# An embedding bag on one core: table chunks cut into bf16 parts in pieces of 224 elements

## The diff under test

Every chunk is cut in pieces of 224 elements: four each of `cut_rest` and `cut_low` for a whole chunk, two each for a half. They stand behind single groups of one-hots: `cut_rest` behind groups 0, 1 and 2 (two pieces behind group 0 for a whole chunk), `cut_low` behind groups 3, 4 and 5 in the same way. For a half chunk the groups are 0, 1 and 3, 4. Which chunk is cut in which stage stays.

```diff
+PIECES = 4
...
-            def cut_rest(f, c, part, parts):
-
-                sl = slice(c * CE + part * CE // parts, c * CE + (part + 1) * CE // parts)
-                if part == 0:
+            def piece_of(c, piece):
+                return slice(c * CE + piece * CE // PIECES, c * CE + (piece + 1) * CE // PIECES)
+
+            def cut_rest(f, c, piece):
+                sl = piece_of(c, piece)
+                if piece == 0:
                     dve.wait_ge(table_in[c], f * 16 + 16)
                 nc.vector.tensor_tensor(table[:, 1, sl], table[:, 0, sl], upper_halves(0)[:, sl],
                                         ALU.subtract).then_inc(rest_done, 1)
                 cuts[0] += 1
-            def cut_low(f, c, part, parts):
-                sl = slice(c * CE + part * CE // parts, c * CE + (part + 1) * CE // parts)
+            def cut_low(f, c, piece):
+                sl = piece_of(c, piece)
                 dve.wait_ge(rest_done, cuts[0])
                 cut = nc.vector.tensor_tensor(table[:, 2, sl], table[:, 1, sl], upper_halves(1)[:, sl], ALU.subtract)
-                if part == parts - 1:
+                if piece == PIECES - 1:
                     cut.then_inc(parts_ready, 1)
+
+            def pieces_behind(i, part, parts):
+
+                n = PIECES // parts
+                return [part * n + q for q in range(n) if q * 3 // n == i % 3]
...
                 for i in range(PER_CHUNK):
                     onehots(f, h, c, i)
-                    if stage in CUTS and i == 1:
-                        cut_rest(f, *CUTS[stage])
-                    if stage in CUTS and i == 4:
-                        cut_low(f, *CUTS[stage])
+                    if stage in CUTS:
+                        table_chunk, part, parts = CUTS[stage]
+                        for piece in pieces_behind(i, part, parts):
+                            (cut_rest if i < 3 else cut_low)(f, table_chunk, piece)
```

## What the kernel has to compute

```python
B, F, V, L, E = (512, 32, 12500, 20, 64)
flat = tables.reshape(F * V, E)
emb = flat[ids + offs]                       # offs = f * V
mask = (jnp.arange(L) < lengths[..., None]).astype(emb.dtype)
pooled = jnp.einsum('bfle,bfl->bfe', emb, mask)
return jnp.nan_to_num(pooled.reshape(B, F * E))
```

## Where the time went without the edit

| | before |
|---|---|
| median of 3 runs | 1072.24 us |
| the profiled execution, its own time | 1069.72 us |
| its span in the trace | 1068.0 us |
| mean granted TensorE clock | 0.987 |
| PE (TensorE matmul) busy | 987.4 us |
| DVE (VectorE) busy | 970.3 us |
| ACT (ScalarE) busy | 984.3 us; before its copies 57.9 us waiting for `pairs` |
| POOL (GpSimd) busy | 819.6 us |
| `cut_rest`, 896 elements, x72 | 1069 ns mean |
| `cut_low`, 896 elements, x72 | 1062 ns mean |
| `cut_rest`, 448 elements, x108 | 583 ns mean |
| `cut_low`, 448 elements, x108 | 600 ns mean |
| VectorE waits of `onehot_p` for `pairs` | 14.8 us |
| chain of waits that ended last | POOL 62%, issue 21%, POOLq 4% |

### Profiler output for the unedited kernel

How to read it: one execution, slowest core, us unless ns; L and a number is a source line. 1 busy time by engine, 2 the same in 40 slices (tenths; PEclk the granted TensorE clock), 3 DMA queues, 4 the chain that set the end, 5 groups by cost and what they waited for, 6 DMA issues and landing times.

```text
span 1068.0 us, 30293 instructions
## 1 busy us (share of the span) xinstructions
PE 987.4 (92%) x10155; PEld 677.2 (63%) x10155; DVE 970.3 (91%) x3014; ACT 984.3 (92%) x1549; POOL 819.6 (77%) x705
## 2 busy tenths in 40 slices
PE   3399999999999999999989999999998989999898
PEld 1166666666666666666656666666665656666567
DVE  9988889899999999999979999998997979989693
ACT  4599999999999999999989999999898999999881
POOL 3877577787787877787777777778777878778783
PEclk9999999999999999999999999999899999999989
DMA  5243233544443444344443526262533435341510
GB/s 212 71 142 102 53 107 86 157 112 118 126 140 116 128 129 125 113 128 145 119 121 94 151 79 190 54 178 65 155 116 99 145 83 158 93 126 28 142 26 18
DMA packets 67936, 121.55 MB, mean 114 GB/s; under 512 B 32689, under 2 KB 34454, under 8 KB 67856
## 3 DMA queue, kind: packets, MB, share of 16 engines
q1 hardware_dynamic: 44640, 99.21, 28.8%
q0 software_dynamic: 22016, 20.93, 9.9%
q10 hardware_dynamic: 1200, 0.67, 0.2%
HBM read 79.67 MB, written 4.80 MB: 79 GB/s over the span
## 4 chain that ended last, share of the span: by engine, by line
POOL 62%; issue 21%; POOLq 4%; PE 2%; ACT 2%; DVE 0%; DMA 0%; ACTq 0%; DVEq 0%
POOL rows L350 55%; POOL out_gathered L360 5%; ACT counts L389 2%; PE sums L420 2%; POOLq L345 2%; POOLq L349 2%; POOL sorted_records L336 1%; PE pairs L410 0%; DMA out_gathered<-gathered,place_now 0%; DVE gathered L644 0%; POOLq L344 0%; POOLq L371 0%; ACTq L110 0%; DVE pooled L624 0%; DVEq L642 0%
## 5 line engine op out<-in xcount | busy, mean ns | idle before, releaser
L389 ACT ACTIVATE counts<-pairs 128x588 fp8e3<-128x588 f32 x1548 | 983.0, 732 | 59.8 <-PE pairs L410 57.9
L350 POOL DMA_INDIRECT rows<-tables,row_now x576 | 685.2, 1190 | 182.6 <-issue 182.6
L420 PE MATMUL sums<-table,counts 128*128 128x192 bf16 x7056 | 737.3, 249 | 0.4 <-ACT counts L389 0.4
L420 PEld LDWEIGHTS sums<-table,counts 128*128 128x128 fp8e3 x7056 | 565.4, 96 | 164.9 <-issue 157.6
L410 PE MATMUL pairs<-onehot_j,onehot_p 64*128 64x294 bf16 x3096 | 348.3, 297 | 67.8 <-DVE onehot_j L582 39.4
L582 DVE TENSOR_SCALAR onehot_j<-ramp,j_of 128x296 bf16<-128x296 f16 x1512 | 409.7, 302 | 0.0
L410 PEld LDWEIGHTS pairs<-onehot_j,onehot_p 64*128 64x128 bf16 x3096 | 111.6, 95 | 213.4 <-DVE onehot_j L582 104.8
L580 DVE TENSOR_TENSOR onehot_p<-ramp,p_of 128x256 bf16<-128x256 f16 x756 | 210.3, 278 | 15.3 <-PE pairs L410 14.8
L644 DVE TENSOR_REDUCE gathered<-rows 128x64 f32<-128x1280 f32 x56 | 132.1, 2360 | 40.3 <-DMA out_gathered<-gathered,place_now 40.2
L596 DVE TENSOR_TENSOR table<-table 128x448 f32<-128x448 f32 (+1 forms) x180 | 140.0, 778 | 19.3 <-DMA table<-tables 19.3
L604 DVE TENSOR_TENSOR table<-table 128x448 f32<-128x448 f32 (+1 forms) x180 | 141.3, 785 | 0.0
(11 more groups left out here) (46 smaller groups left out, 48.3 us busy)
## 6 DMA issues: line engine op xcount, KB each, us to landing
table<-tables SPq DMA_DIRECT2D x126, 448.0 KB
rows<-zeros SPq DMA_DIRECT2D x56, 640.0 KB
rows<-tables,row_now POOLq DMA_INDIRECT x576
out_counted<-pooled SPq DMA_DIRECT2D x18, 128.0 KB
sorted_records<-records,rank POOLq DMA_INDIRECT x56
row_now<-sorted_records SPq DMA_DIRECT2D x56, 10.5 KB
out_gathered<-gathered,place_now POOLq DMA_INDIRECT x56
rows<-lookup_ids SPq DMA_DIRECT2D x1, 731.0 KB, 8.1
```

What stands on the lines that cost most here:

```text
L350: nc.gpsimd.indirect_dma_start(out=rows[:, k, l * E:(l + 1) * E], out_offset=None, in_=table_rows, in_offset=bass.IndirectOffsetOnAxis(ap= ...
L389: nc.scalar.activation(dst, src, ACT.Copy, scale=HALVED, saturate=False).then_inc(counts_saved, 1)
L420: last = nc.tensor.matmul(sums[h][:, k * PARTS * E:(k + 1) * PARTS * E], counts[h][:, j, k * P:(k + 1) * P], parts[:, :, j, :, 1], start=( ...
```

## Forecast, written ahead of the run

Two limits were to meet at 1040 us: ScalarE, with about 32 us of waits to win, and VectorE, 1072 - 55 + 23. Bursts add a little: 1042 us, range 1034 to 1058.

## Timing with the edit

Slower: a run takes 1.5% more time than it did.

The changed kernel took 1088.84 us (median of 10 runs, 1082.49 to 1104.95) against 1072.09 us for the kernel before (1068.07 to 1074.67): a ratio of 1.0149, 95% interval 1.0125 to 1.0174. Measured again later, beside the kernel before on the same chip, it took 1073.98 us against 1074.25: 1.0011, interval 0.9983 to 1.0040. So the change costs between nothing and 1.5%; it was forecast to gain 3%. The ratios compare the mean times of fast executions: one of the ten first ones (1104.95 us, at a granted clock of 0.978 where the others have 0.985 or more) is left out.

The account below looks back on a forecast made before the run.

Parts of the forecast that it names:

- What sets the end: Second half of the kernel before: GpSimd's gathers set the pace; VectorE waits 40.2 us for gathered rows and ScalarE starves behind it.
- Its 32: ScalarE's winnable waits: 57.9 us in all, about 26 us of it in the first 60 us, so about 32 us.
- The step that failed: GpSimd's gathers: shorter cuts hold one up at most about 0.25 us; mean 1.04 to 1.10 us, 50 to 85 us less.
- The second term: VectorE's cuts, 360 becoming 1008: a piece occupies 0.25 to 0.29 us, 272 us in place of about 249, +23 us.
- The rival named: On VectorE, pieces do not overlap neighbours: 0.34 us each, 343 us against 281, about 1079 us; chance of slower 0.05.

## Afterwards

### Why the prediction was wrong

The changed kernel was measured twice, at 1088.84 us and later at 1073.98, and each measurement has a trace; the kernel before stood at 1072.09 and 1074.25 us beside them. "Pieces" are the cuts of 224 elements; in "same pieces, adjacent" the pieces of a cut are put together in the cut's old place.

**What sets the end was read rightly.** The prediction said that GpSimd's gathers set the second half of the kernel before. With one gather per tile that kernel takes 1036.7 us instead of 1073.98: the gathers cost 37 us, where the prediction said 32 of ScalarE's waits and 40 of VectorE's. (Its 32 should have been 34: of the 26 us in which ScalarE was idle in the first 60, 23.9 are waits for `pairs`.)

**The step that failed: "a gather can lose at most about 0.25 us (0.5 where two pieces touch)", so the mean falls to 1.04 to 1.10 us and GpSimd saves 50 to 85 us.** The mean went from 1190 to 1191 ns (1185 in the second trace), and gathers and stores together from 746.6 to 755.3 us (746.1 in the second). This is the main cause of the measured outcome: the gathers and stores that set the end took no less time. The prediction took the hold-up for the rest of one cut and left gathers that begin ahead of a cut at nothing, since the one held gather among its rows began inside one. From the timelines, how many gathers begin where, and what they took beyond 1.00 us each, in all:

| a gather begins | before | changed, first trace | changed, second trace | same pieces, adjacent |
|---|---|---|---|---|
| inside a cut | 257, 92.9 us | 195, 41.7 us | 189, 40.3 us | 176, 52.3 us |
| at most 0.2 us ahead of one | 9, 7.1 us | 90, 57.8 us | 90, 54.3 us | 16, 8.9 us |
| elsewhere | 310, 9.2 us | 291, 10.4 us | 297, 12.2 us | 384, 22.5 us |

Inside the cuts the forecast came true: a gather there loses 0.21 us on the mean instead of 0.36, which saves 51 us. But the gathers that begin just ahead of a cut lose 51 us more. They are 90 instead of 9 and lose 0.64 us each (in each of the two traces one very long gather is 7 us of the sum), more than the 0.30 us of a piece: begun 0.16 us ahead of a pair, one stood through the pair and the one-hot behind it, 1.93 us in all. The pieces stand in 864 places, the cuts before in 360; put back into 360 places, at the same work, only 16 gathers begin just ahead, the mean is 1145 ns, and the kernel takes 1065.0 us. The number of places alone doesn't give the tenfold rise from 9 to 90; what else sets it is open. One-hots alone hold hardly anything up: in the kernel before, the 244 gathers with no cut in the next 1 us took 1.01 us on the mean.

In classes of length, gathers under 1.1 us fell from 353 of 576 to 267, those of 1.1 to 1.4 us rose from 115 to 219, those of 1.4 to 1.85 us fell from 94 to 63, and longer ones rose from 14 to 27.

Span less the busy time of gathers and stores is nearly one number wherever GpSimd ends the chain, which shows that its work sets the time (in the fourth row the two adjacent `cut_low` pieces of a whole chunk stand two groups of one-hots later; in the last all cuts are of 448 elements, spread in the same way):

| kernel | span | gathers and stores | difference |
|---|---|---|---|
| before | 1068.0 | 746.6 | 321.4 |
| changed, first trace | 1079.7 | 755.3 | 324.4 |
| changed, second trace | 1069.8 | 746.1 | 323.7 |
| one pair of pieces moved | 1061.3 | 736.7 | 324.6 |
| pieces of 448 | 1065.8 | 741.9 | 323.9 |

The rise of the first trace, 8.7 us, is less than its three long hold-ups (instructions of 8.16, 6.20 and 3.41 us, 14.8 us more than usual ones); the second trace has one, of 8.18 us. So the two traced executions, of 1081.47 and 1071.56 us, are one kernel with more and with fewer of them. That the medians of 1088.84 and 1073.98 us differ for the same reason is inferred and not shown: no trace is of an execution as slow as 1088.

The Trainium skill, page "SBUF — State Buffer", section "SBUF: two separate sides", says that VectorE and GpSimd share a port pair as an exclusive lock for a whole instruction. VectorE takes it in a two-port mode or, against a GpSimd operation that reads SBUF, with two SBUF inputs; whichever operation starts first keeps it. A cut has two inputs in SBUF, and a gather reads its row numbers there. This case's trace agrees where a gather begins inside a cut (1.54 us instead of 1.00) and where the `rows` reduction, with one input, runs 2.4 us beside gathers of 1.00 us. It does not agree on who starts first: the gather that began 0.16 us ahead of a pair was held all the same (1.93 us), and the measurement decides.

**The second term: a piece occupies "0.25 to 0.29 us, I take 272: +23 us".** It occupies 0.30 us, the median from start to start, so 1008 take 302 us against about 253 (0.99 and 0.51 us for the longer cuts): +49 us. The piece was taken as its 340 ns less the overlap of the long cuts; the profile gives it 382 ns. With one gather per tile in both kernels, the time rose from 1036.7 to 1057.88 us, and 73% of the chain that ended last was then VectorE. So 1042 us could not be reached even with nearly free gathers; the best was about 1058. In the changed kernel this loss lies under GpSimd's, in the second trace only just: VectorE waits there for gathered rows for 4.4 us in all. It shows when GpSimd is relieved: with the same pieces standing together the kernel takes 1065.0 us and VectorE is 78% of the chain.

The Trainium skill, page "Perfetto Trace Analysis", section "Optimizing Scalar/DVE Operations", gives a VectorE operation on SBUF about 60 ns of overhead per instruction. Here the two longer cuts put an element at 1.056 ns ((986 - 513) / 448), which leaves 63 of the piece's 299.4 ns: the trace agrees.

**The rival named was the wrong one.** The prediction's way to a slower time was that pieces do not overlap their neighbours, at 1079 us. VectorE did get slower, by more than I took, but the pieces do overlap their neighbours, by 80 ns, and with one gather per tile they give 1058 us. The slower side was reached through GpSimd, to which the prediction gave no bad case at all.

**What is open.** Why a gather finds no way in for 7 us, though gaps of 0.2 to 0.6 us, filled with one-hots, stand between the pieces, and yet once gets in near a seam between adjacent pieces, isn't settled. The places of the pieces are not the whole of it. Moving one pair left no gather or store over 2.3 us in one trace and lowered the time by 8 us at least, but with all pieces adjacent one gather still took 5.37 us. Nor is it only the rhythm of the gathers: with pieces and one gather per tile, 4 of 56 took 3.50 to 7.79 us. Cuts that need only one input from SBUF, which could tell whether the second input is what stops the gather, were not tried.

### What to carry to other kernels

When another engine can't get in during your instructions, count the meetings as well as their length, and among them those that begin just ahead of your instruction: cutting 360 operations into 1008 in 864 places left the mean hold-up where it was, and the places of the pieces, at equal work, were worth 8 to 23 us. Take the floor of every engine before splitting its work: VectorE was busy 97 us of 100, and pieces with a fixed part of 63 of their 299 ns each raised the time with hardly any gathers by 21 us. Here pieces of 448 gave 1.3%, and pieces of 224 at the same groups nothing or a loss.

### What the runs showed of the hardware that was not expected

A GpSimd instruction that issues an indirect DMA can be held up for 7 us by VectorE operations none of which lasts over 0.45 us: 8.16 and 6.20 us in one trace, 8.18 us in another; and 9.03 us with pieces of 448, which last up to 0.66 us. Ten GpSimd instructions of gathers and stores took over 3 us in the traces of the kernels with pieces of 224 and 448. Counted back by 0.95 us from their ends, all ten got in within 0.3 us of the start of one of two things on VectorE: the cleaning of `pooled` (five) or a reduction (five). None of the ten got in at a one-hot between pieces.

A gather that begins up to 0.2 us ahead of a cut is held up too: in the first trace 90 such gathers lost 0.64 us each, while those that began 0.2 to 0.3 us ahead lost 0.01 (only 5). And adjacent pieces hold the gathers up less than the same pieces with one-hots between them: the mean is 1145 ns against 1185 to 1191.
